# Offsets of a deformable convolution: partial sums added in pairs, one distance product an axis

**Profile.** The page is one execution under the profiler, slowest core; times in us unless marked ns, Lnnn a source line. Parts: engine busy times, 40 slices in busy tenths (PEclk is TensorE's granted clock), DMA queues, the critical chain, the costliest instruction groups (busy, mean ns, idle before and its releaser), DMA issues.

```text
span 1588.0 us, 28169 instructions
## 1 busy us (share of the span) xinstructions
PE 1507.4 (95%) x9491; PEld 997.6 (63%) x9492; DVE 1063.6 (67%) x2154; ACT 1006.6 (63%) x1820; POOL 909.2 (57%) x563
## 2 busy tenths in 40 slices
PE   4999999956999999999999999999999999999998
PEld 3777778733666566666666666665666666666664
DVE  4888888864666666666666666666666666666664
ACT  2555555535677676667667766666677766666663
POOL 3555555725566566655566666555566665655561
PEclk9999999977999999999999999999999999999999
DMA  4333334336667666666666666766666666666550
GB/s 141 105 118 117 115 109 120 93 110 171 174 209 220 186 196 191 194 192 183 191 196 184 192 191 190 205 193 185 190 189 205 196 191 180 193 195 189 170 158 28
DMA packets 190710, 268.12 MB, mean 169 GB/s; under 512 B 19810, under 2 KB 128382, under 8 KB 190590
## 3 DMA queue, kind: packets, MB, share of 16 engines
q1 hardware_dynamic: 190590, 266.60, 57.3%
HBM read 188.33 MB, written 78.18 MB: 168 GB/s over the span
## 4 chain that ended last, share of the span: by engine, by line
PE 71%; issue 12%; POOL 7%; SPq 3%; DVE 3%; ACT 2%; DMA 1%; POOLq 0%; ACTq 0%; DVEq 0%
PE bank L851 31%; PE pair L816 23%; PE pair L867 7%; PE pair L896 6%; POOL samples_hi L1613 4%; DVE z_lo L1393 2%; PE pair L831 2%; PE pair L834 2%; POOL samples_lo L1579 1%; POOL rstd L1567 1%; ACT samples_hi L1071 1%; ACT abg_space L1044 1%; DMA hat_x<-hats 1%; SPq L622 1%; SPq L611 0%
## 5 line engine op out<-in xcount | busy, mean ns | idle before, releaser
L1667 POOL TENSOR_TENSOR weights<-hy_all,hx_all 112x768 f32<-112x768 f32 x384 | 723.1, 1917 | 494.2 <-PE bank L851 445.6
L1383 DVE SCALAR_TENSOR_TENSOR samples_lo<-bank,samples_hi 128x288 f16<-128x288 f32 (+1 forms) x1024 | 455.1, 464 | 335.0 <-ACT samples_hi L1071 327.2
L1071 ACT ACTIVATE samples_hi<-bank 128x288 f16<-128x288 f32 (+1 forms) x1024 | 402.9, 421 | 313.5 <-PE bank L851 293.0
L851 PE MATMUL bank<-weights,zT 112*128 112x288 f32 (+1 forms) x2176 | 596.8, 403 | 0.0
L851 PEld LDWEIGHTS bank<-weights,zT 112*128 112x128 f32 x2176 | 380.5, 190 | 131.4 <-issue 36.4
L816 PE MATMUL pair<-samples_hi,w_hi 128*128 128x512 f16 x576 | 218.7, 380 | 1.3 <-DVE samples_lo L1383 1.3
L816 PE MATMUL pair<-samples_lo,w_hi 128*128 128x512 f16 x576 | 217.5, 378 | 0.0
L816 PE MATMUL pair<-samples_hi,w_lo 128*128 128x512 f16 x576 | 217.3, 377 | 0.0
L867 PE MATMUL pair<-ident,z 128*112 128x128 f32 x1088 | 172.4, 273 | 8.3 <-DVE zT L1403 7.1
L867 PEld LDWEIGHTS pair<-ident,z 128*112 128x112 f32 x1088 | 133.0, 134 | 64.8 <-DVE zT L1403 8.3
L973 ACT ACTIVATE samples_hi<-pair,nbias,rstd 128x512 f32<-128x512 f32 x64 | 49.8, 777 | 153.9 <-PE pair L715 98.3
(11 more groups left out here) (141 smaller groups left out, 1772.7 us busy)
## 6 DMA issues: line engine op xcount, KB each, us to landing
hy_all<-hat_y SPq DMA_DIRECT2D x384, 192.0 KB
hx_all<-hat_x SPq DMA_DIRECT2D x384, 192.0 KB
hat_y<-hats SPq DMA_DIRECT2D x256, 126.0 KB
raw<-x_pad SPq DMA_DIRECT2D x68, 272.0 KB, 4.3
x_pad<-hy_all SPq DMA_DIRECT2D x64, 272.0 KB, 3.4
weights<-in_x SPq DMA_DIRECT2D x64, 256.0 KB, 3.0
out<-y SPq DMA_DIRECT2D x32, 512.0 KB, 3.6
hat_x<-hats SPq DMA_DIRECT2D x128, 72.0 KB
```

What stands on the lines that cost most here:

```text
L851: mm = nc.tensor.matmul(sampled_step(n, p)[:, :, c0 - first:c1 - first], zT[0:WPIX, u * WINDOWS + w, :], weights[0:WPIX, u, :, c0:c1], sta ...
L1071: nc.scalar.activation(samples_hi[:, u, :, c0:c1], sampled_step(n, p), ACT.Copy).then_inc(samples_ready, 1)
L1383: nc.vector.scalar_tensor_tensor(out=samples_lo[:, u, :, c0:c1], in0=sampled_step(n, p), scalar=1.0, in1=samples_hi[:, u, :, c0:c1], op0=A ...
L1667: nc.gpsimd.tensor_tensor(to, hy_all[0:WPIX, i * TROWS:(i + 1) * TROWS, :], hx_all[0:WPIX, i * TROWS:(i + 1) * TROWS, :], ALU.mult).then_i ...
```

**Starting point.**

| what | value |
|---|---|
| time, median of 3 runs (range) | 1591.7 us (1590.01 to 1593.29) |
| profiled execution: its own time, its span | 1589.83 us, 1588.0 us |
| mean granted TensorE clock | 0.983 of full speed |
| TensorE matmul (PE) busy | 1507.4 us (95%) |
| VectorE (DVE) busy | 1063.6 us (67%) |
| ScalarE (ACT) busy | 1006.6 us (63%) |
| GpSimd (POOL) busy | 909.2 us (57%) |
| chain that ended last: PE, issue, POOL, SP's queue | 71%, 12%, 7%, 3% |
| one unit, from one first distance product (L831) to the next | 900.08 to 918.69 us |
| hats L1368, waiting for dist L1064, 700 to 1300 us | 34.2 us in 32 waits |

**Task.**

```python
x = x + _L0_conv_ref(_gn(x), ...)      # first layer: gated product of rows, then residual
x = x + _L1_conv_ref(_gn(x), w_off, b_off, w_def)

def _L1_conv_ref(x, w_off, b_off, w_def):
    x = relu(x)
    offset = conv3x3(x, w_off) + b_off          # 18 channels: (dy, dx) of 9 taps
    py = base_y + offset[:, :, 0]               # base = pixel + tap shift
    px = base_x + offset[:, :, 1]
    samp = bilinear_gather(x, py, px)           # 9 taps a pixel
    return einsum('bckhw,ock->bohw', samp, w_def)
```

**Modification.** The four partial sums become two: ScalarE writes rows 64 to 113 of the bank, scaled, to `offs_far` (f32, 50 rows), and VectorE adds rows 0 to 49 to them (`offs_sum`). ScalarE rounds that sum to f16 in rows 0 to 49 of `offs_parts`, GpSimd writes the rest that f16 dropped into rows 64 to 113, and one product an axis with `select` sums all. `offs_far` and `offs_sum` lie in `dist`. In `ORDER` the steps `r0` (rounding) and `p0` (the low part on GpSimd, behind its last product) are new, `P0` stands before `s6`, and `Q0` and `G0` (distance products and distances; hats) stand later in the unit. The lines that only add the semaphores are left out of the diff.

```diff
--- before.py
+++ after.py
@@ -67,7 +67,9 @@
 CHUNK = TROWS * HALF
 PIECES = 2 * TAPS // TROWS
 IN_OFF = 16 * 3
-IN_SELECT, SELECT_STEPS = 16 * (29 + BIAS_PARTS), 8
+SUMS = 32 + NOFF
+EDGES = 4
+IN_SELECT, SELECT_STEPS = 16 * (29 + BIAS_PARTS), 9
 BIAS_STEPS = 8
 BAND_STEPS, ROW_STEPS = 12, 2 + 4 * TAPS
 ABG_STEPS = 11
@@ -212,9 +214,10 @@
         z_near = (abg_space[:, 0:(UW + 2) * (BR + 2)]
                   .rearrange("p (w r) -> p w r", w=UW + 2))
         z_hi, z_lo = (sb(n, [P, UW + 2, BR + 2], F16) for n in ("z_hi", "z_lo"))
-        offs_hi, offs_lo = (sb(n, [SUM_ROWS, BW], F16) for n in ("offs_hi", "offs_lo"))
+        offs_parts = sb("offs_parts", [SUM_ROWS, BW], F16)
         farthest = sb("farthest", [P, BANDS])
         dist = sb("dist", [P, 2, BW])
+        offs_far, offs_sum = (dist[0:64, i] for i in range(2))
         hats = sb("hats", [P, 2, BW])
 
 
...
...
@@ -423,8 +429,8 @@
 
 
         ORDER = [(step[0], int(step[1:])) for step in (
-            "h0 s0 s1 s2 k0 h1 c0 c1 s3 s4 T0 k1 z0 z1 O0 s5 s6 P0 k2 c2 c3 s7 s8 T1 c4 k3 c5 s9 s10 "
-            "Q0 k4 c6 G0 T2 s11 s12 c7 k5 T3 s13 s14 c8 T4 s15 R0").split()]
+            "h0 s0 s1 s2 k0 h1 c0 c1 s3 s4 T0 k1 z0 z1 O0 s5 P0 s6 r0 k2 c2 c3 s7 s8 T1 c4 k3 c5 s9 s10 "
+            "k4 c6 T2 s11 s12 c7 k5 p0 T3 s13 s14 Q0 c8 G0 T4 s15 R0").split()]
 
         def hats_landed(n):
 
@@ -447,7 +453,7 @@
         def bands(eng, stages):
 
             ahead = {"c": -1, "s": 0, "k": 1, "T": 1, "z": 2, "h": 3, "O": 3, "P": 3, "Q": 3,
-                     "G": 3, "R": 3}
+                     "G": 3, "R": 3, "p": 3, "r": 3}
             for n in range(-AHEAD, BANDS + 1):
                 for kind, j in ORDER:
                     m = n + ahead[kind]
@@ -553,7 +559,7 @@
 
             def group(g, s):
                 if isinstance(g, int) and g == 5:
-                    sp.wait_ge(select_set, SELECT_STEPS - 1)
+                    sp.wait_ge(select_set, SELECT_STEPS - 2)
                     sp.dma_start(chosen[RAW_AT:RAW_AT + NOFF], chosen[0:NOFF]
                                  ).then_inc(in_select, 16)
                 if isinstance(g, int) and g == 7:
@@ -828,12 +834,9 @@
                 by_half = "p (w h r) -> p h w r"
                 for axis in range(2):
                     to = pairs[0][:, axis, :].rearrange("p (h w r) -> p h w r", h=2, r=HR)
-                    nc.tensor.matmul(to, select[:, axis, :],
-                                     offs_hi[:].rearrange(by_half, h=2, r=HR),
-                                     start=True, stop=False)
-                    mm = nc.tensor.matmul(to, select[0:CONST_AT, axis, :],
-                                          offs_lo[0:CONST_AT, :].rearrange(by_half, h=2, r=HR),
-                                          start=False, stop=True)
+                    mm = nc.tensor.matmul(to, select[:, axis, :],
+                                          offs_parts[:].rearrange(by_half, h=2, r=HR),
+                                          start=True, stop=True)
                 mm.then_inc(located, 1)
 
             def sample(n, u, p):
@@ -1051,11 +1054,17 @@
 
             def evict_offsets(n, u, _):
                 act.wait_ge(off_done, n + 1)
+                wait(act, hats_ready, n)
+                wait(act, reached, n)
+                nc.scalar.activation(
+                    offs_far[0:SUMS, :], bank[B_OFF][64:64 + SUMS, :], ACT.Copy,
+                    scale=unscale[64:64 + SUMS, OFF:OFF + 1]).then_inc(off_far, 1)
+
+            def round_offsets(n, u, _):
+                act.wait_ge(off_summed, n + 1)
                 wait(act, located, n)
-                nc.scalar.activation(
-                    offs_hi[0:CONST_AT, :],
-                    bank[B_OFF][0:CONST_AT, :], ACT.Copy,
-                    scale=unscale[0:CONST_AT, OFF:OFF + 1]).then_inc(off_high, 1)
+                nc.scalar.activation(offs_parts[0:SUMS, :], offs_sum[0:SUMS, :],
+                                     ACT.Copy).then_inc(off_high, 1)
 
             def distances(n, u, _):
                 act.wait_ge(located, n + 1)
@@ -1085,7 +1094,7 @@
             act.wait_ge(scaling, W_STEPS)
             act.wait_ge(final, FINAL_STEPS)
             bands(act, {"Q": distances, "s": copy_samples, "T": copy_windows,
-                        "z": make_z, "h": cast_z, "O": evict_offsets})
+                        "z": make_z, "h": cast_z, "O": evict_offsets, "r": round_offsets})
 
 
         @block.vector
@@ -1232,9 +1241,11 @@
                 elif g == 6:
                     dve.wait_ge(in_select, IN_SELECT + 16)
                     nc.vector.tensor_copy(select[0:BIAS_AT], chosen[0:BIAS_AT])
-                    nc.vector.tensor_copy(offs_hi[RAW_AT:SUM_ROWS, :],
+                    nc.vector.memset(offs_parts[:], 0.0).then_inc(select_set, 1)
+                elif g == 7:
+                    dve.wait_ge(select_set, SELECT_STEPS - 1)
+                    nc.vector.tensor_copy(offs_parts[RAW_AT:SUM_ROWS, :],
                                           ramps[RAW_AT:SUM_ROWS, :]).then_inc(select_set, 1)
-                elif g == 7:
                     dve.wait_ge(scaling, 7)
                     nc.vector.tensor_scalar(w_top_all[:], bank[B_W][:, 0:2], TINY, None,
                                             ALU.max).then_inc(scaling, 1)
@@ -1351,14 +1362,12 @@
 
             def split_offsets(n, u, _):
 
-                dve.wait_ge(off_high, n + 1)
-                wait(dve, located, n)
+                dve.wait_ge(off_far, n + 1)
+                wait(dve, off_split, n)
                 nc.vector.scalar_tensor_tensor(
-                    out=offs_lo[0:CONST_AT, :],
-                    in0=bank[B_OFF][0:CONST_AT, :],
-                    scalar=unscale[0:CONST_AT, OFF:OFF + 1],
-                    in1=offs_hi[0:CONST_AT, :],
-                    op0=ALU.mult, op1=ALU.subtract).then_inc(off_split, 1)
+                    out=offs_sum[0:SUMS, :], in0=bank[B_OFF][0:SUMS, :],
+                    scalar=unscale[0:SUMS, OFF:OFF + 1], in1=offs_far[0:SUMS, :],
+                    op0=ALU.mult, op1=ALU.add).then_inc(off_summed, 1)
 
             def make_hats(n, u, _):
 
@@ -1654,13 +1663,18 @@
             for kx in range(3):
                 for c0, c1 in ((0, kx * HR), (kx * HR + HALF, CW)):
                     if c0 < c1:
-                        nc.gpsimd.memset(by_column_tap(weights)[0:WPIX, :, :, kx, c0:c1], 0.0)
+                        nc.gpsimd.memset(by_column_tap(weights)[0:WPIX, :, :, kx, c0:c1],
+                                         0.0).then_inc(edges_set, 1)
 
             def weigh(n, u, i):
 
                 pool.wait_ge(hat_in[i], 32 * n + 32)
                 if i == 0:
                     wait(pool, sampled, STEPS * (n - 1))
+                if i == 0 and n == 0:
+                    pool.wait_ge(off_split, 2)
+                if i == 0 and n > 0:
+                    wait(pool, off_split, min(n + 2, BANDS))
                 first = weights[0:WPIX, u, i * TROWS, :]
                 to = bass.AP(tensor=first.tensor, offset=first.offset,
                              ap=[first.ap[0], [CW + HR, TROWS], [1, HALF]])
@@ -1668,7 +1682,17 @@
                                         hx_all[0:WPIX, i * TROWS:(i + 1) * TROWS, :],
                                         ALU.mult).then_inc(weights_ready, 1)
 
-            bands(pool, {"k": weigh})
+            def low_offsets(n, u, _):
+                pool.wait_ge(off_high, n + 1)
+                wait(pool, located, n)
+                if n >= 2:
+                    pool.wait_ge(weights_ready, PIECES * (n - 1))
+                else:
+                    pool.wait_ge(edges_set, EDGES)
+                nc.gpsimd.tensor_tensor(offs_parts[64:64 + SUMS, :], offs_sum[0:SUMS, :],
+                                        offs_parts[0:SUMS, :], ALU.subtract).then_inc(off_split, 1)
+
+            bands(pool, {"k": weigh, "p": low_offsets})
 
 
 # ---- launch: one core; inputs and outputs as the reference has them ----
```

More of the change, by code:

```diff
@@ L315, in preact_conv_kernel @@
         off_done = sem("off_done")
+        off_far = sem("off_far")
+        off_summed = sem("off_summed")
         off_high = sem("off_high")
@@ L325, in preact_conv_kernel @@
         weights_ready = sem("weights_ready")
+        edges_set = sem("edges_set")
         z_turned = sem("z_turned")
```

**Estimate beforehand.** The prediction took TensorE's stream of matmuls to bound the band stage. From 1591.7 us it took 29.4 us for two products, added 11 us for a new wait and 3 us for the start: 1576 us, range 1562 to 1588.

**Effect.** The kernel now needs 2.3% less time.

The changed kernel took 1556.2 us (median of 4 runs, 1554.93 to 1556.8), the kernel before 1592.2 us (4 runs, 1590.01 to 1593.29): ratio 0.9769, 95% interval 0.9756 to 0.9781. That is 36 us less, more than the 29.4 us that the two removed products alone could give by the prediction, and outside its range of 1562 to 1588 us.

A forecast was written before the change was run, and what follows sets the result against it.

The forecast's parts named there:

- the two products: Band stage, TensorE: two of four distance products fewer a unit, 0.23 us each over 64 bands, 29.4 us less.
- TensorE sets the pace: Band stage: matmul follows matmul through the whole unit, and the other engines wait for TensorE.
- what was added is hidden: Band units: the added work on ScalarE and GpSimd was to lie mostly beside TensorE.
- GpSimd's subtraction: Each band unit: one subtraction of 512 elements a row, about 1.26 us, fitting GpSimd's 7.25 us idle before its products.
- ScalarE's second pass: Each band unit: a second pass of 50 rows on ScalarE, while it has idle time.
- The later store of the hats: Band units: hats stored half a unit later, loads still have most of a unit before GpSimd needs them; nothing charged.
- a new wait of TensorE: Unit's end: hats between y and the low part delay the next convolution product by about 0.17 us, 11 us in all.
- the most the change can give: Whole kernel: the gain was capped at the two products' 29.4 us, giving 1562 us.
- 3 us for the start of the bands: Start of the bands: nothing hides GpSimd's 1.26 us and ScalarE's second pass; twice that costs about 3 us.

**Why the prediction was wrong.**

The change took two of four distance products a unit from TensorE, added a pass on ScalarE and a subtraction on GpSimd, and moved the products, the distances and the hats towards the unit's end. The prediction was 1576 us (1562 to 1588); the kernel took 1556.2 us, from 1592.2 us. Of these 36 us the two products give about 29 us, the main cause. About 10 us more come from ten long units that became nearly as short as the others, and a few us are lost again, most of them ahead of the sixth unit.

- Right: TensorE sets the pace, and the two products are worth 0.23 us each in each of 64 units, 29.4 us. The common unit fell from 18.61 to 18.15 us, which is 29 us over 64 units, and with each product issued twice in the changed kernel the time rose by 27.2 us.
- Right: what was added is hidden. GpSimd's subtraction takes 1.15 us (1.26 us was estimated) and was done well ahead of the products; ScalarE's second pass waits 0.9 us in each unit for VectorE's sum, and TensorE doesn't notice. The later store of the hats costs nothing either: with the order of the steps changed alone, the common unit stayed at 18.61 us.
- Wrong: a new wait of TensorE of 0.17 us a unit, 11 us in all, for VectorE's last low part of the samples (what f16 dropped of them), which was to come late behind the output (`y`) and the hats at the unit's end. It is zero. The order of work there was foreseen, but the recorded lengths were added up, and on VectorE the record of an instruction starts 0.07 to 0.09 us before that of the one ahead ends: `y` from 909.41, hats from 910.20, low part from 910.81 us. The two overlaps, 0.09 and 0.07 us, are just the wait that was forecast: the low part started as soon as ScalarE's high part of the samples had ended (910.78 us), as it did before. The low part ended at 911.42 us and the matmul came at 911.50 us with nothing idle.
- Wrong, by being left out: "the most the change can give" was said to be the 29.4 us of the products. Ten units of the 64 took 19.83 us before and not 18.61 us, and this second kind of unit was never looked at; one unit was taken for all. In these ten, ScalarE makes the pixels in two pieces, so VectorE's low part of the pixels for the offset convolution (`z_lo`) came 0.15 us later or more, started just behind a product of GpSimd and waited for its end (2.4 us in place of 0.85). The hats moved to where GpSimd starts its products, so the first of these took 2.22 us in place of 1.8, the third started later than `z_lo`, and the ten units lost 10.2 us beside what each unit saved. With the order of the steps changed alone the kernel took 1577.3 us against 1591.6 us, and with GpSimd's products put off by a 0.44 us memset alone 1579.7 us; with a 1.68 us memset in the changed kernel `z_lo` took over 2.1 us in 52 of 64 units and the kernel 1613.8 us.
- Too dear in sum: 3 us for the start of the bands. The first two units there do take 1.0 to 1.5 us longer each, but the next three are shorter (16.75, 18.13 and 18.29 us where they were 19.09, 19.09 and 19.70 us). From the last statistics of the first layer (336.35 us before, 338.07 us after) to the start of the sixth unit the bands take 101.5 us before and 100.3 us after, 1.2 us less, where two products fewer in six units are 2.7 us. How much of that is the two products and how much other waits was not separated. The first layer's end itself lies between 336.24 and 338.07 us in the six traces, with the old second layer and with the new one.

So of the 20 us between 1576 and 1556, 11 us are the wait that didn't come and some 10 us the long units; the 1 us by which they overshoot is not traced to a cause.

**What to carry to other kernels.**

Look at every unit of a periodic kernel before one is taken for all: list the starts of one instruction that comes once a unit and take the differences; a second kind of unit is a term of the sum. Compare the minimum, median and maximum length of the same instruction: where they differ at the same shape, a wait may be hidden in its length, and for a VectorE instruction beside GpSimd the first question is who started first. When a margin of 0.1 to 0.2 us decides, take starts from a trace and not sums of lengths, which count the overlap of neighbouring records twice.

**What the runs showed of the hardware.**

- `z_lo` (VectorE's low part of the pixels for the offset convolution: two inputs in SBUF, 660 elements a row) and GpSimd's product (two inputs in SBUF, 768 elements a row) exclude each other: 0.85 and 2.48 us where VectorE started first by 0.07 us, 2.44 and 1.84 us where GpSimd started first by 0.11 us. An interval of 0.2 us in the start decided over 1.2 us of a unit. The wait is in no idle time of these two engines, only in the recorded length of the one that came second.
- The hats (VectorE, one input in SBUF, f32 to f32) hold GpSimd as well: with the hats running until 910.88 us, GpSimd's first product, recorded from 910.35 us, took 2.22 us, where one without a neighbour takes 1.8 us. It goes the other way too: in seven units of the changed kernel with a 1300-column memset on GpSimd, the memset took 1.18 us and the hats, recorded from the same moment (to 0.01 us), 1.73 us in place of 0.68 us. The Trainium skill's "SBUF — State Buffer", section "Who interferes with whom", says the same of VectorE in its 2-port modes, that whoever issues first gets the shared pair for the whole instruction. These numbers fit it; no run here shows in which mode the hats ran.
- An idle engine can be moved for gain or loss: 0.4 us more of GpSimd work a unit made one kernel 12 us faster, 1.2 us more (recorded as 1.68 us with its wait for the hats) made another 58 us slower, and GpSimd was idle for nearly 5 us or more a unit in both.
